# An eight-step recurrence with its state x kept in SBUF by GpSimd, in place of sums of x on TensorE

## The chip, the cores and the metric

The program runs on one core of a Trainium2 chip (trn2). The metric is the device time in microseconds (us) of one launch. The kernel before took 2627.17 us, the median of 3 runs that lie between 2618.97 and 2627.64 us.

## What is computed

The reference is a chain of four layers on x of shape (4, 1024, 128), all in float32: a causal attention layer that holds a small recurrence, a mixture of eight experts, a selective scan, and a second attention. The change touches the recurrence in the first layer:

```python
ctx = attn.reshape(b * s, d)
xs = _ln(x, g1, b1).reshape(b * s, d)
vs = jnp.zeros_like(xs)

def step(carry, _):
    xs, vs = carry
    u = jnp.tanh(ctx @ w_ctx + xs @ w_x + b_inl)
    vn = vs + DT * (u - xs - vs)
    xn_ = xs + DT * vn
    return ((xn_, vn), None)
(xs, vs), _ = jax.lax.scan(step, (xs, vs), None, length=NUM_ITERS)
x = x + xs.reshape(b, s, d)
```

NUM_ITERS is 8 and DT is 0.1. There are 4096 rows of 128 values. The kernel carries g = v / 0.1. In exact arithmetic a step is g_s = tanh(...) + 0.9 g_(s-1) - x_s and x_(s+1) = x_s + 0.01 g_s.

## The kernel before

The program is a row of stages with a barrier between them. The stage of interest (lines 907 to 1079) comes third, behind the projections and the first attention. It works with the 128 features on the partitions and the 4096 rows along the free axis, cut into chunks of 512 columns. A hardware loop runs twice (`TR` = 2); a trip holds four chunks (`C` = 4), so that the chunks of a trip hide each other's latency. Each chunk owns two banks of PSUM, `g_bank[c][0]` and `g_bank[c][1]`.

A trip does, in this order: load, normalise and project the attention output; a layer norm (helpers `norm_pe`, `norm_act`, `norm_dve`, lines 169 to 206) that leaves x_0 in `G_XS`; the eight steps; the addition of x_8 to the residual `G_XA`; a second norm; the feed-forward; a third norm. Each engine runs its own list of instructions in order, written by hand, and waits on semaphores. No planner or scheduler is involved.

The steps before the change, each of them over the chunks 0 to 3:

- TensorE, line 972, adds `W_STEP` (0.01 w_x) times `G_GV` (g) to bank 0, which so always holds ctx w_ctx + x_s w_x. Line 974 adds `MINUS_STEP` (-0.01 times the identity) times g to bank 1, which so holds -x_(s+1). Line 967 starts bank 1 with -x_0.
- ScalarE, line 1010, takes the tanh of bank 0 into `G_TT`.
- VectorE, line 1052, forms 0.9 g + tanh in place in `G_TT`; line 1044 (`velocity`) adds bank 1 and gives the new g. Step 0 has g = tanh - x_0 in line 1048. After the last step line 1061 subtracts bank 1 from the residual.
- GpSimd only makes three constant matrices at the start of the stage (lines 1075 to 1077).

A float32 matmul of 128x512 is issued twice and so has two records in the trace. A slot below means one chunk of one step; a trip has 32 slots, 28 of them after step 0.

Of the kernel before, what the change touches and what calls it, by code (L numbers as in the profile page):

```python
# [67 lines left out]
def build(nc, a, out):  # L68
# [12 lines left out]
    with ExitStack() as ctx:  # L81
# [55 lines left out]
        def chunks(slot):  # L137

            return [work[:, slot, c * CH:(c + 1) * CH] for c in range(2)]
# [672 lines left out]
        with nc.Block() as block:  # L812
# [82 lines left out]
            def _(pool):  # L895
                with pool.Fori(0, B) as b:
# [11 lines left out]
        TR = B * S // CH // C  # L908
        G_SQ, G_RSTD, G_NRM, G_CTX, G_XA = (chunks(2 * i) + chunks(2 * i + 1) for i in range(5))
        G_XS, G_GV, G_TT = (chunks(k) + chunks(k + 1) for k in (10, 14, 16))  # L910
        W_STEP, MINUS, MINUS_STEP = (work[:, 20, i * P:(i + 1) * P] for i in range(3))
        G_OL = chunks(18) + chunks(19)
        G_DEN = [v_tok[:, c * CH:(c + 1) * CH] for c in range(C)]
        G_HID = [work[:, 10 + 2 * c:12 + 2 * c, :].rearrange("p a n -> p (a n)").rearrange("p (m n) -> p m n", m=4)
                 for c in range(C)]
# [1 line left out]
        g_tiles = (G_SQ, G_RSTD, [g_bank[c][0] for c in range(C)], [g_bank[c][1] for c in range(C)])  # L917
        ln = norm_sems("g_norm")
        g_ol = [sem(f"g_ol{c}") for c in range(C)]
        cs = {k: sem("g_" + k) for k in ("den_log", "den_inv", "ol", "att", "ctx", "xa", "rec", "tanh", "pull", "vel", "minus_x", "xa2", "ffh", "gelu",  # L920
                                         "ffy", "xa3", "xr1", "consts")}
        M = FF // P

# [3 lines left out]
        with nc.Block() as block:  # L927
# [13 lines left out]

            @block.tensor
            def _(pe):
                pe.wait_ge(cs["consts"], 3)
                with pe.Fori(0, TR) as t:
                    n = t * C + 1

                    def lnv(i):
                        return t * (3 * C) + C * i + 1

                    def ready(s, value):
                        return lambda e, c: e.wait_ge(s, value + c)


                    for c in range(C):
                        pe.wait_ge(cs["ol"], n + c)
                        pe.wait_ge(cs["xr1"], n + c)
                        nc.tensor.matmul(g_bank[c][1], w["out_w"][:, :], G_OL[c], start=True, stop=True).then_inc(cs["att"], 1)
                    norm_pe(pe, ln, lnv(0), G_XA, ready(cs["xa"], n), tiles=g_tiles)


                    for c in range(C):
                        pe.wait_ge(ln["affine"], t * (2 * C) + 1 + c)
                        nc.tensor.matmul(g_bank[c][0], w["w_ctx"][:, :], G_CTX[c], start=True, stop=False)
                        nc.tensor.matmul(g_bank[c][0], w["w_x"][:, :], G_XS[c], start=False,
                                         stop=True).then_inc(cs["rec"], 1)
                        nc.tensor.matmul(g_bank[c][1], MINUS, G_XS[c], start=True, stop=True)
                    for s in range(STEPS):
                        for c in range(C):
                            pe.wait_ge(cs["vel"], t * (C * STEPS) + C * s + c + 1)  # L970
                            if s + 1 < STEPS:
                                nc.tensor.matmul(g_bank[c][0], W_STEP, G_GV[c], start=False, stop=True,  # L972
                                                 skip_group_check=True).then_inc(cs["rec"], 1)
                            nc.tensor.matmul(g_bank[c][1], MINUS_STEP, G_GV[c], start=False, stop=True,
                                             skip_group_check=True).then_inc(cs["minus_x"], 1)
                    norm_pe(pe, ln, lnv(1), G_XA, ready(cs["xa2"], n), tiles=g_tiles)

                    for m in range(M):
                        for c in range(C):
                            if m == 0:  # L980
                                pe.wait_ge(ln["affine"], t * (2 * C) + C + 1 + c)
                            else:
                                pe.wait_ge(cs["gelu"], t * (C * M) + C * (m - 1) + c + 1)
                            nc.tensor.matmul(g_bank[c][0], w["ff_w1"][:, m * P:(m + 1) * P], G_NRM[c], start=True,
                                             stop=True).then_inc(cs["ffh"], 1)
                    for c in range(C):
                        pe.wait_ge(cs["gelu"], t * (C * M) + C * (M - 1) + c + 1)
                        for m in range(M):
                            mm = nc.tensor.matmul(g_bank[c][1], w["ff_w2"][:, m, :], G_HID[c][:, m, :], start=(m == 0),
                                                  stop=(m == M - 1))  # L990
                        mm.then_inc(cs["ffy"], 1)
                    norm_pe(pe, ln, lnv(2), G_XA, ready(cs["xa3"], n), tiles=g_tiles)

            @block.scalar
            def _(act):
                with act.Fori(0, TR) as t:
                    def lnv(i):
                        return t * (3 * C) + C * i + 1

                    act.preload_act_table_set("natural_log_exp_and_others")  # L1000
                    for c in range(C):
                        act.wait_ge(g_ol[c], t * 32 + 32)
                        nc.scalar.activation(G_DEN[c], G_DEN[c], ACT.Ln).then_inc(cs["den_log"], 1)
                        act.wait_ge(cs["den_log"], t * C + c + 1)
                        nc.scalar.activation(G_DEN[c], G_DEN[c], ACT.Exp, scale=-1.0).then_inc(cs["den_inv"], 1)
                    norm_act(act, ln, lnv(0), tiles=g_tiles)
                    for s in range(STEPS):
                        for c in range(C):
                            act.wait_ge(cs["rec"], t * (C * STEPS) + C * s + c + 1)
                            nc.scalar.activation(G_TT[c], g_bank[c][0], ACT.Tanh, bias=col("b_inl")).then_inc(cs["tanh"], 1)  # L1010
                    act.preload_act_table_set("natural_log_exp_and_others")
                    norm_act(act, ln, lnv(1), tiles=g_tiles)
                    for m in range(M):
                        for c in range(C):
                            act.wait_ge(cs["ffh"], t * (C * M) + C * m + c + 1)
                            nc.scalar.activation(G_HID[c][:, m, :], g_bank[c][0], ACT.Gelu,
                                                 bias=col("ff_b1", m)).then_inc(cs["gelu"], 1)
                    act.preload_act_table_set("natural_log_exp_and_others")
                    norm_act(act, ln, lnv(2), tiles=g_tiles)

            @block.vector
            def _(dve):
                dve.sem_inc(cs["xr1"], C)
                with dve.Fori(0, TR) as t:
# [14 lines left out]


                    def velocity(s, c):
                        dve.wait_ge(cs["pull"], t * (C * (STEPS - 1)) + C * (s - 1) + c + 1)
                        dve.wait_ge(cs["minus_x"], t * (C * STEPS) + C * (s - 1) + c + 1)
                        nc.vector.tensor_tensor(G_GV[c], G_TT[c], g_bank[c][1], ALU.add).then_inc(cs["vel"], 1)

                    for c in range(C):
                        dve.wait_ge(cs["tanh"], t * (C * STEPS) + c + 1)
                        nc.vector.tensor_tensor(G_GV[c], G_TT[c], G_XS[c], ALU.subtract).then_inc(cs["vel"], 1)
                    for s in range(1, STEPS):
                        for c in range(C):  # L1050
                            dve.wait_ge(cs["tanh"], t * (C * STEPS) + C * s + c + 1)
                            nc.vector.scalar_tensor_tensor(out=G_TT[c], in0=G_GV[c], scalar=0.9, in1=G_TT[c], op0=ALU.mult,
                                                           op1=ALU.add).then_inc(cs["pull"], 1)
                            if c:
                                velocity(s, c - 1)
                            elif s > 1:
                                velocity(s - 1, C - 1)
                    velocity(STEPS - 1, C - 1)
                    for c in range(C):
                        dve.wait_ge(cs["minus_x"], t * (C * STEPS) + C * STEPS - C + 1 + c)  # L1060
                        nc.vector.tensor_tensor(G_XA[c], G_XA[c], g_bank[c][1], ALU.subtract).then_inc(cs["xa2"], 1)
                    norm_dve(dve, ln, lnv(1), G_NRM, "g2", "b2", tiles=g_tiles)
                    for c in range(C):
                        dve.wait_ge(cs["ffy"], n + c)
# [8 lines left out]
            @block.gpsimd  # L1073
            def _(pool):
                pool.tensor_scalar(W_STEP, w["w_x"][:, :], 0.01, None, ALU.mult).then_inc(cs["consts"], 1)
                pool.tensor_scalar(MINUS, w["ident"][:, :], -1.0, None, ALU.mult).then_inc(cs["consts"], 1)
                pool.tensor_scalar(MINUS_STEP, w["ident"][:, :], -0.01, None, ALU.mult).then_inc(cs["consts"], 1)

        end_phase()

# [1106 lines left out]
```

## Time and profile before

| | |
|---|---|
| median of 3 runs | 2627.17 us |
| lowest and highest | 2618.97 and 2627.64 us |
| the profiled execution, own time | 2627.72 us |
| its span, first to last instruction | 2625.9 us |
| TensorE / VectorE / ScalarE / GpSimd busy | 80% / 71% / 57% / 25% of the span |
| mean granted TensorE clock | 0.894 of full speed |
| first trip's steps, first tanh to last tanh | 649.17 to 703.32 us |
| second trip's steps, first tanh to last tanh | 774.19 to 828.34 us |

The span leaves out 1.8 us of the launch. The busy shares are averages over stages with different limits; for a change in one stage the rows of that stage count. In a timeline a row gives the start, the time it covers, the engine, the line, the output and the inputs, and in square brackets the idle time of the engine ahead of it with what ended it. Rows of one kind that follow each other closely are merged (x2, x4).

### The profile page before, as it was taken

What the parts mean: (1) busy time and instruction counts of PE and PEld (TensorE: products, weight loads), DVE (VectorE), ACT (ScalarE), POOL (GpSimd) and SP (SyncE); (2) the same over time, 40 slices, a digit from 0 to 9 for tenths busy, and PEclk for the clock granted to TensorE, in tenths of its full rate; (3) what the DMA queues carried; (4) which work ended last, traced back from release to release, by engine and by line L of the source; (5) the groups of instructions that cost most, each with busy time, mean ns of one, the idle gap of its engine ahead of it and who ended that gap; (6) DMA issues with size and microseconds to landing.
All of it is one profiled execution on the core that took longest, in us unless ns stands there. A gap on an engine that the chain in (4) does not pass through costs nothing. (4 is left out here: it accounts for less than half of the span.)

```text
span 2625.9 us, 37919 instructions
## 1 busy us (share of the span) xinstructions
PE 2101.3 (80%) x13707; PEld 813.3 (31%) x13707; DVE 1852.9 (71%) x2994; ACT 1490.5 (57%) x2123; POOL 657.1 (25%) x889
## 2 busy tenths in 40 slices
PE   4489999986989748477878878873899999999975
PEld 2133333332434438123323333320222222222212
DVE  3478888872646325168777787864899999999943
ACT  4326666665455426155455544532577777777774
POOL 0100000000000064457776677752000000000000
PEclk8669999998999869689888888885899999999996
DMA  4531111113000012111222222212010101010003
GB/s 122 155 115 61 48 45 61 48 32 115 0 0 0 0 53 63 29 57 61 77 75 62 65 78 75 81 56 71 7 44 25 43 25 43 26 42 27 28 25 87
DMA packets 126770, 139.63 MB, mean 53 GB/s; under 512 B 31160, under 2 KB 88344, under 8 KB 126240
## 3 DMA queue, kind: packets, MB, share of 16 engines
q1 hardware_dynamic: 124544, 133.10, 16.9%
q0 software_dynamic: 2048, 4.20, 0.5%
q8 instruction: 107, 1.75, 0.3%
q14 instruction: 71, 0.58, 0.1%
HBM read 82.81 MB, written 52.82 MB: 52 GB/s over the span
## 5 line engine op out<-in xcount | busy, mean ns | idle before, releaser
L607 DVE TENSOR_REDUCE m_cat<-ps 128x1 f32<-128x512 f32 (+3 forms) x1824 | 1041.5, 628 | 123.8 <-PE ps L486 72.9
L580 ACT ACTIVATE work<-ps 128x1024 f32<-128x1024 f32 (+3 forms) x896 | 785.5, 932 | 384.8 <-PE ps L516 223.4
L486 PE MATMUL ps<-work 50*128 50x512 bf16 (+3 forms) x1792 | 509.3, 376 | 142.3 <-DMA work<-scratch_q 61.6
L547 PE MATMUL ps<-work 128*32 128x512 f32 (+3 forms) x3584 | 439.5, 562 | 0.8 <-ACT work L580 0.5
L1926 POOL TENSOR_TENSOR work<-work 128x512 f32<-128x512 f32 x256 | 326.2, 1280 | 97.2 <-DVE work L1823 93.0
L486 PEld LDWEIGHTS ps<-work 50*128 50x128 bf16 x1792 | 134.0, 93 | 676.7 <-DVE m_cat L607 520.3
L516 PE MATMUL ps<-work 53*128 53x512 bf16 (+3 forms) x1792 | 283.3, 359 | 21.6 <-ACT work L580 14.0
L1573 PE MATMUL ps<-work,w_ident 128*128 128x512 f32 x512 | 275.8, 666 | 1.5 <-DVE w_W L1830 1.0
L1703 ACT ACTIVATE ps<-work,a_neg 128x512 f32<-128x512 f32 x256 | 174.5, 687 | 131.0 <-DVE work L1823 130.6
L628 POOL CAST m_parts<-m_neg 40x128 bf16<-40x128 f32 x48 | 13.7, 285 | 884.2 <-DVE m_neg L619 884.2
L1811 DVE TENSOR_TENSOR work<-work,ps 128x1024 f32<-128x1024 f32 x128 | 154.0, 1203 | 47.2 <-PE ps L1565 38.9
L1823 DVE TENSOR_TENSOR_SCAN work<-ps,small,work 128x512 f32<-128x512 f32 x128 | 160.1, 1272 | 38.1 <-issue 22.0
L1823 DVE TENSOR_TENSOR_SCAN work<-ps,work 128x512 f32<-128x512 f32 x128 | 152.0, 1211 | 35.9 <-issue 23.0
L1573 PEld LDWEIGHTS ps<-work,w_ident 128*128 128x128 f32 x512 | 109.2, 217 | 146.3 <-issue 123.1
L516 PEld LDWEIGHTS ps<-work 53*128 53x128 bf16 x1792 | 90.4, 95 | 97.5 <-ACT work L580 59.0
L1511 PE MATMUL ps<-w_W,w_ff_w 128*128 128x512 f32 x128 | 72.3, 697 | 31.8 <-POOL w_W L1904 31.2
L493 PE MATMUL ps<-w_mask_qk_h,w_ident_h 64*128 64x64 bf16 (+1 forms) x1024 | 96.0, 211 | 0.0
L547 PEld LDWEIGHTS ps<-work 128*32 128x32 f32 x3584 | 71.3, 108 | 79.3 <-issue 56.1
L1565 PE MATMUL ps<-bc_parts,w_bc_sel 96*128 96x512 bf16 x128 | 51.9, 406 | 49.2 <-DVE work L1811 48.1
L1236 ACT ACTIVATE work<-ps,work 128x128 f32<-128x128 f32 x156 | 44.5, 368 | 69.8 <-PE ps L1197 69.8
L1010 ACT ACTIVATE work<-ps,w_cols 128x512 f32<-128x512 f32 x64 | 44.0, 687 | 65.7 <-PE ps L972 57.7
L185 ACT ACTIVATE work<-ps 128x512 f32<-128x512 f32 x48 | 28.7, 597 | 92.3 <-PE ps L173 92.3
(298 smaller groups left out, 2494.3 us busy)
## 6 DMA issues: line engine op xcount, KB each, us to landing
work<-scratch_c SPq DMA_DIRECT2D x128, 256.0 KB, 3.2
scratch_o<-work SPq DMA_DIRECT2D x64, 256.0 KB, 2.2
work<-scratch_k SPq DMA_DIRECT2D x128, 100.0 KB
work<-scratch_q SPq DMA_DIRECT2D x128, 100.0 KB
scratch_q<-work SPq DMA_DIRECT2D x48, 128.0 KB, 2.4
scratch_k<-work SPq DMA_DIRECT2D x48, 128.0 KB, 2.4
scratch_q<-w_W SPq DMA_DIRECT2D x48, 128.0 KB, 2.8
scratch_k<-w_W SPq DMA_DIRECT2D x48, 128.0 KB, 2.7
```

The lines of the kernel that those rows point to most:

```text
L486: mm = nc.tensor.matmul(dst2[par][:, 0:width], q_cols(p, 2 * pr + par, qt * P, P)[rows, :], KP[p][rows, pr, half * CH:half * CH + width], ...
L493: mm = nc.tensor.matmul(dst2[par][:, at:width], w["ident_h"][rows, part, :], w["mask_qk_h"][rows, part, 64 * part:P], start=False, stop=pa ...
L516: mm = nc.tensor.matmul(SB[pr][:, par, off:CH], KP[p][rows, pr, kc * P:(kc + 1) * P], q_cols(p, 2 * pr + par, qh * CH + off, CH - off)[row ...
L547: mm = nc.tensor.matmul(OB[32 * j:32 * j + 32, off:CH], VP[p][:, kc, j, :], src, start=(kc == 0), stop=(kc == lastk[qh]))
L580: nc.scalar.activation(EB[slot_at[n]][pr][:, :, off:CH], SB[pr][:, :, off:CH], ACT.Exp, scale=SCALE).then_inc(sems["exp_done"], 1)
L607: nc.vector.tensor_reduce(dst, SA[bank_at(gi, i, par) % 3][:, 0:width], AX.X, ALU.max).then_inc(sems["scores1_read"], 1)
L1511: mm = nc.tensor.matmul(M2, W_TAP[tap // 2][:, tap % 2, o, :], P_PAD[:, tap:tap + CH], start=(tap == 0), stop=(tap == KC - 1))
L1573: nc.tensor.matmul(Y[i], w["ident"][:, :], HC[n % 3][:, i, :], start=(k == 0), stop=(k == DS - 1)).then_inc(cs["y_sum"], 1)
L1703: nc.scalar.activation(DA[i], DL[u % 2][:, i, :], ACT.Exp, scale=a_neg[:, i * DS + k:i * DS + k + 1]).then_inc(cs["da"], 1)
L1811: nc.vector.tensor_tensor(DBU[k % 2], DU[u % 2], rows, ALU.mult).then_inc(cs["dbu"], 1)
L1823: nc.vector.tensor_tensor_scan(HS[k % 2][:, i, :], DA[i], DBU[k % 2][:, i, :], first, ALU.mult, ALU.add).then_inc(cs["scan"], 1)
L1926: nc.gpsimd.tensor_tensor(HC[n % 3][:, i, :], HS[k % 2][:, i, :], CR[n % 4], ALU.mult).then_inc(cs["hc"], 1)
```

## The change

GpSimd now keeps x in SBUF: two sets of tiles, `G_X[0]` (= `G_XS`) and `G_X[1]`, are written in turn. ScalarE forms 0.01 g in `G_DX` (line 1010 of the changed kernel, in `change`) and GpSimd adds it to x (line 1099). VectorE forms `G_Q` = 0.89 g_s - x_s (line 1059, `rest`), which is 0.9 g_s - x_(s+1), ahead of the next tanh; after the tanh only `G_TT + G_Q` is left (line 1053). TensorE loses lines 967 and 974, and two of three constants are gone. `G_DX` and `G_Q` lie in the tiles of the norm, `G_SQ` and `G_RSTD`. The residual now gets x_8 from SBUF (line 1075).

```diff
-        W_STEP, MINUS, MINUS_STEP = (work[:, 20, i * P:(i + 1) * P] for i in range(3))
+        W_STEP = work[:, 20, 0:P]
+        G_X = [G_XS, chunks(12) + chunks(13)]
+        G_DX, G_Q = G_SQ, G_RSTD
...
-                pe.wait_ge(cs["consts"], 3)
+                pe.wait_ge(cs["consts"], 1)
...
-                        nc.tensor.matmul(g_bank[c][1], MINUS, G_XS[c], start=True, stop=True)
-                    for s in range(STEPS):
+                    for s in range(STEPS - 1):
                         for c in range(C):
                             pe.wait_ge(cs["vel"], t * (C * STEPS) + C * s + c + 1)
-                            if s + 1 < STEPS:
-                                nc.tensor.matmul(g_bank[c][0], W_STEP, G_GV[c], start=False, stop=True,
-                                                 skip_group_check=True).then_inc(cs["rec"], 1)
-                            nc.tensor.matmul(g_bank[c][1], MINUS_STEP, G_GV[c], start=False, stop=True,
-                                             skip_group_check=True).then_inc(cs["minus_x"], 1)
+                            nc.tensor.matmul(g_bank[c][0], W_STEP, G_GV[c], start=False, stop=True,
+                                             skip_group_check=True).then_inc(cs["rec"], 1)
...
+                    def change(s, c):
+                        at = t * (C * STEPS) + C * s + c
+                        act.wait_ge(cs["vel"], at + 1)
+                        if s:
+                            act.wait_ge(cs["x"], at - C + 1)
+                        nc.scalar.mul(G_DX[c], G_GV[c], 0.01).then_inc(cs["dx"], 1)
+
                     for s in range(STEPS):
                         for c in range(C):
+                            if s:
+                                change(s - 1, c)
                             act.wait_ge(cs["rec"], t * (C * STEPS) + C * s + c + 1)
                             nc.scalar.activation(G_TT[c], g_bank[c][0], ACT.Tanh, bias=col("b_inl")).then_inc(cs["tanh"], 1)
+                    for c in range(C):
+                        change(STEPS - 1, c)
...
                     def velocity(s, c):
-                        dve.wait_ge(cs["pull"], t * (C * (STEPS - 1)) + C * (s - 1) + c + 1)
-                        dve.wait_ge(cs["minus_x"], t * (C * STEPS) + C * (s - 1) + c + 1)
-                        nc.vector.tensor_tensor(G_GV[c], G_TT[c], g_bank[c][1], ALU.add).then_inc(cs["vel"], 1)
-
+                        dve.wait_ge(cs["tanh"], t * (C * STEPS) + C * s + c + 1)
+                        dve.wait_ge(cs["rest"], t * (C * (STEPS - 1)) + C * (s - 1) + c + 1)
+                        nc.vector.tensor_tensor(G_GV[c], G_TT[c], G_Q[c], ALU.add).then_inc(cs["vel"], 1)
+
+                    def rest(s, c):
+                        dve.wait_ge(cs["vel"], t * (C * STEPS) + C * s + c + 1)
+                        if s:
+                            dve.wait_ge(cs["x"], t * (C * STEPS) + C * (s - 1) + c + 1)
+                        nc.vector.scalar_tensor_tensor(out=G_Q[c], in0=G_GV[c], scalar=0.89, in1=G_X[s % 2][c], op0=ALU.mult,
+                                                       op1=ALU.subtract).then_inc(cs["rest"], 1)
+
+                    for s in range(STEPS):
+                        for c in range(C):
+                            if s:
+                                velocity(s, c)
+                            else:
+                                dve.wait_ge(cs["tanh"], t * (C * STEPS) + c + 1)
+                                nc.vector.tensor_tensor(G_GV[c], G_TT[c], G_XS[c], ALU.subtract).then_inc(cs["vel"], 1)
+                            if c and s + 1 < STEPS:
+                                rest(s, c - 1)
+                        if s + 1 < STEPS:
+                            rest(s, C - 1)
                     for c in range(C):
...
-                        dve.wait_ge(cs["minus_x"], t * (C * STEPS) + C * STEPS - C + 1 + c)
-                        nc.vector.tensor_tensor(G_XA[c], G_XA[c], g_bank[c][1], ALU.subtract).then_inc(cs["xa2"], 1)
+                        dve.wait_ge(cs["x"], t * (C * STEPS) + C * STEPS - C + 1 + c)
+                        nc.vector.tensor_tensor(G_XA[c], G_XA[c], G_X[STEPS % 2][c], ALU.add).then_inc(cs["xa2"], 1)
...
-                pool.tensor_scalar(MINUS, w["ident"][:, :], -1.0, None, ALU.mult).then_inc(cs["consts"], 1)
-                pool.tensor_scalar(MINUS_STEP, w["ident"][:, :], -0.01, None, ALU.mult).then_inc(cs["consts"], 1)
+                with pool.Fori(0, TR) as t:
+                    for s in range(STEPS):
+                        for c in range(C):
+                            at = t * (C * STEPS) + C * s + c
+                            pool.wait_ge(cs["dx"], at + 1)
+                            if s + 1 < STEPS:
+                                pool.wait_ge(cs["rest"], t * (C * (STEPS - 1)) + C * s + c + 1)
+                            if s:
+                                pool.wait_ge(cs["x"], at - C + 1)
+                            nc.gpsimd.tensor_tensor(G_X[(s + 1) % 2][c], G_X[s % 2][c], G_DX[c], ALU.add).then_inc(cs["x"], 1)
```

How VectorE's list changes, in the middle of the steps. Before (L1052 is 0.9 g + tanh, L1044 the velocity, with an input in PSUM, `ps`; `work` is SBUF):

```order
L1052 SCALAR_TENSOR_TENSOR work<-work 128x512
L1042 ISA
L1044 TENSOR_TENSOR work<-work,ps 128x512
L1051 REGISTER_ALU
L1052 SCALAR_TENSOR_TENSOR work<-work 128x512
```

In the changed kernel (L1053 is the velocity, L1059 `rest`), from the third chunk of a step on:

```order
L1053 TENSOR_TENSOR work<-work 128x512
L1059 SCALAR_TENSOR_TENSOR work<-work 128x512
L1051 REGISTER_ALU
L1052 REGISTER_ALU
L1053 TENSOR_TENSOR work<-work 128x512
L1059 SCALAR_TENSOR_TENSOR work<-work 128x512 x2
```

The count per chunk is two in both. The velocity now has both inputs in SBUF, and `rest` of a chunk stands behind the velocity of the next one.

How ScalarE's list changes, from the end of step 0 into step 1. Before, only L1010 (the tanh) stands here, four to a step. In the changed kernel L1017 is the tanh and L1010 is 0.01 g:

```order
L1017 ACTIVATE work<-ps,w_cols 128x512
L1010 ACTIVATE work<-work 128x512
L1016 REGISTER_ALU
L1017 ACTIVATE work<-ps,w_cols 128x512
L1010 ACTIVATE work<-work 128x512
L1016 REGISTER_ALU
L1017 ACTIVATE work<-ps,w_cols 128x512
```

And at the end of the steps:

```order
L1017 ACTIVATE work<-ps,w_cols 128x512
L1010 ACTIVATE work<-work 128x512 x4
L1020 ACT_TABLE_LOAD
```

The first 0.01 g stands behind the four tanh of step 0, the last four behind the last tanh and ahead of the table load.

## Rows read from the trace of the kernel before

**Rows 1.** The page: span, busy time of each engine
```profile
span 2625.9 us, 37919 instructions
PE 2101.3 (80%) x13707; PEld 813.3 (31%) x13707; DVE 1852.9 (71%) x2994; ACT 1490.5 (57%) x2123; POOL 657.1 (25%) x889
```

**Rows 2.** Windows: stretch, busy of PE PEld DVE ACT POOL, PEclk, DMA share, GB/s
```profile
658.00:704.00 46.00, 46.00 (x109) 20.38 (x108) 33.90 (x53) 18.54 (x27) 0.00 (x0) 1.00 0.00 1
```

**Rows 3.** Waits, 655 to 705 us: who waited for whom, total, times, longest
```profile
ACT work L1010 <- PE ps L972: 28.8, 28, 1.0
```

**Rows 4.** Timeline, 671 to 675.5 us: one slot on TensorE, between two tanh
```profile
672.42 0.69 ACT L1010 ACTIVATE work<-ps,w_cols 128x512 f32<-128x512 f32 x1 [1.03 <-PE ps L972]
...
673.08 1.02 PE L972 MATMUL ps<-work 128*128 128x512 f32 x2
...
673.93 1.02 PE L974 MATMUL ps<-work 128*128 128x512 f32 x2
...
674.13 0.69 ACT L1010 ACTIVATE work<-ps,w_cols 128x512 f32<-128x512 f32 x1 [1.03 <-PE ps L972]
```

**Rows 5.** Groups by form, 655 to 706 us: busy, mean ns | idle before
```profile
L974 PE MATMUL ps<-work 128*128 128x512 f32 x61 | 30.7, 593 | 0.0
L972 PE MATMUL ps<-work 128*128 128x512 f32 x56 | 28.6, 592 | 0.0
...
L1052 DVE SCALAR_TENSOR_TENSOR work<-work 128x512 f32<-128x512 f32 x28 | 19.4, 693 | 13.2 <-ACT work L1010 13.2
L1044 DVE TENSOR_TENSOR work<-work,ps 128x512 f32<-128x512 f32 x28 | 19.0, 680 | 0.0
```

**Rows 6.** Timeline, 640 to 690 us: first velocity and fourth tanh of step 0
```profile
649.89 0.69 DVE L1048 TENSOR_TENSOR work<-work 128x512 f32<-128x512 f32 x1 [0.73 <-ACT work L1010]
...
655.25 0.69 ACT L1010 ACTIVATE work<-ps,w_cols 128x512 f32<-128x512 f32 x1 [1.89 <-PE ps L965]
```

**Rows 7.** Timeline, 703 to 712 us: the end of the steps, first trip
```profile
703.32 0.69 ACT L1010 ACTIVATE work<-ps,w_cols 128x512 f32<-128x512 f32 x1 [1.03 <-PE ps L972]
...
705.84 2.48 DVE L1061 TENSOR_TENSOR work<-work,ps 128x512 f32<-128x512 f32 x4
...
707.41 3.60 PE L173 MATMUL ps<-work,w_centre_w 128*128 128x512 f32 x8
...
709.99 0.19 PEld L173 LDWEIGHTS ps<-work,w_centre_w 128*128 128x128 f32 x1 [0.24 <-issue]
```

**Rows 8.** One line, ScalarE from SBUF to SBUF: duration ns min/median/max
```profile
L196 ACT ACTIVATE work<-work x48: 629/630/632, 29.5 to 2616.6; 128x512 f32<-128x512 f32 x48
```

**Rows 9.** Timeline, 1126 to 1145 us, selective scan: GpSimd beside VectorE, both inputs SBUF
```profile
1126.75 2.48 POOL L1909 TENSOR_TENSOR work<-work 128x512 f32<-128x512 f32 x2 [24.24 <-ACT work L1688]
...
1129.19 3.12 POOL L1914 TENSOR_TENSOR work<-work 128x512 f32<-128x512 f32 x2
1129.56 1.63 DVE L1799 SCALAR_TENSOR_TENSOR bc_parts<-w_W,w_cols 96x512 bf16<-96x512 bf16 x1
```

**Rows 10.** Timeline, 1188 to 1198 us: the same pair of lines, next chunk
```profile
1192.54 0.86 DVE L1799 SCALAR_TENSOR_TENSOR bc_parts<-w_W,w_cols 96x512 bf16<-96x512 bf16 x1
1192.81 2.93 POOL L1914 TENSOR_TENSOR work<-work 128x512 f32<-128x512 f32 x2
```

**Rows 11.** One line, VectorE, all eight: duration ns min/median/max
```profile
L1799 DVE SCALAR_TENSOR_TENSOR bc_parts<-w_W,w_cols x8: 734/848/1634, 1129.6 to 1677.1; 96x512 bf16<-96x512 bf16 x8
```

**Rows 12.** Timeline, 1141 to 1145 us: GpSimd beside VectorE with a PSUM input
```profile
1142.28 1.26 POOL L1926 TENSOR_TENSOR work<-work 128x512 f32<-128x512 f32 x1
1143.11 1.20 DVE L1811 TENSOR_TENSOR work<-work,ps 128x1024 f32<-128x1024 f32 x1
```

**Rows 13.** The costliest groups of the page: GpSimd's addition-like instruction, all 256
```profile
L1926 POOL TENSOR_TENSOR work<-work 128x512 f32<-128x512 f32 x256 | 326.2, 1280 | 97.2 <-DVE work L1823 93.0
```

**Rows 14.** Windows, columns as in rows 2: TensorE's clock ahead of the steps
```profile
625.00:646.00 21.00, 14.79 (x25) 4.75 (x26) 9.97 (x15) 10.53 (x18) 0.00 (x0) 0.79 0.64 191
```

**Rows 15.** Timeline, 880 to 960 us: four norm matmuls after an idle TensorE
```profile
882.13 5.76 PE L173 MATMUL ps<-x_res,w_centre_w 128*128 128x512 f32 x8 [6.76 <-PEq L96]
```

More of the change, by code:

```diff
@@ L919, in build @@
         g_ol = [sem(f"g_ol{c}") for c in range(C)]
-        cs = {k: sem("g_" + k) for k in ("den_log", "den_inv", "ol", "att", "ctx", "xa", "rec", "tanh", "pull", "vel", "minus_x", "xa2", "ffh", "gelu",
+        cs = {k: sem("g_" + k) for k in ("den_log", "den_inv", "ol", "att", "ctx", "xa", "rec", "tanh", "rest", "vel", "dx", "x", "xa2", "ffh", "gelu",
                                          "ffy", "xa3", "xr1", "consts")}
@@ L1041, in velocity @@
                     def velocity(s, c):
-                        dve.wait_ge(cs["pull"], t * (C * (STEPS - 1)) + C * (s - 1) + c + 1)
-                        dve.wait_ge(cs["minus_x"], t * (C * STEPS) + C * (s - 1) + c + 1)
-                        nc.vector.tensor_tensor(G_GV[c], G_TT[c], g_bank[c][1], ALU.add).then_inc(cs["vel"], 1)
-                    for c in range(C):
-                        dve.wait_ge(cs["tanh"], t * (C * STEPS) + c + 1)
-                        nc.vector.tensor_tensor(G_GV[c], G_TT[c], G_XS[c], ALU.subtract).then_inc(cs["vel"], 1)
@@ L1049, in _ @@
[L1049 to L1057, printed above, removed]
@@ L1058, in _ @@
-                    velocity(STEPS - 1, C - 1)
-                    for c in range(C):
-                        dve.wait_ge(cs["minus_x"], t * (C * STEPS) + C * STEPS - C + 1 + c)
-                        nc.vector.tensor_tensor(G_XA[c], G_XA[c], g_bank[c][1], ALU.subtract).then_inc(cs["xa2"], 1)
+                        dve.wait_ge(cs["tanh"], t * (C * STEPS) + C * s + c + 1)
+                        dve.wait_ge(cs["rest"], t * (C * (STEPS - 1)) + C * (s - 1) + c + 1)
+                        nc.vector.tensor_tensor(G_GV[c], G_TT[c], G_Q[c], ALU.add).then_inc(cs["vel"], 1)
```

## Prediction

> **What bounds the kernel now.** I read the page first [rows 1]: TensorE is the busiest engine of the whole and GpSimd the idlest. That says little about this stage, so I went on to the windows of the steps [rows 2]: from 658 to 704 us TensorE is busy for all 46.00 us at full clock (1.00, its level of 2.4 GHz), VectorE for 33.90, ScalarE for 18.54, GpSimd for nothing. The waits say the same [rows 3]: ScalarE waits 28 times in a trip for the matmul of line 972, 28.8 us together, some 1.03 us each. The timeline gives the price [rows 4]: from one tanh to the next 674.13 - 672.42 = 1.71 us pass, and line 972 and line 974 take turns at 673.93 - 673.08 = 0.85 us each, 0.86 in the mean. So a slot costs two matmuls, 1.72 us, and the 28 slots of a trip run from the fourth tanh at 655.25 [rows 6] to the last at 703.32 us [rows 7]: 48.07 us, or 1.717 each. VectorE's two instructions take 0.693 and 0.680 us [rows 5] and fit beneath that. TensorE sets the pace, and half of what it does there is the sum of x.
>
> **The change, part by part.** All for one trip; the second one repeats it.
>
> 1. *Lines 967 and 974 go.* TensorE's share of a slot falls from 1.72 to 0.86 us. By itself that could give back up to 28 x 0.86 = 24 us, if nothing else took over. At the start there is a sure piece: three matmuls of line 967 stand ahead of the fourth chunk's first tanh, which so starts at 655.25 - 3 x 0.86 = 652.7 us. The two constants that go (GpSimd, start of the stage) are hidden: the loads of the stage come later than they do. Worth nothing, and nothing if that cover were gone, as TensorE waits for the first load anyhow.
>
> 2. *ScalarE gets a second instruction per slot*, 0.01 g. The nearest row is its activation from SBUF to SBUF, 0.63 us [rows 8]. With the tanh of 0.69 that makes at most 1.32 us a slot: below today's 1.72. It stands ahead of the next tanh in ScalarE's list, so it would hold up that tanh if its own wait (the chunk's velocity, and the x of a step earlier) were late. If x is late, ScalarE waits with it, and everything behind it.
>
> 3. *VectorE keeps two instructions per slot*, 0.69 us each at most. Alone that is 1.38 us a slot. What changes is their operands. Before, the velocity has one input in PSUM; now both it and `rest` read two tiles of SBUF.
>
> 4. *GpSimd gets 32 additions* of 128x512. The same form elsewhere has a mean of 1.28 us over 256 [rows 13] and 1.26 where nothing disturbs it [rows 12]; I take 1.27. Alone this would be the longest of a slot, 1.27 us and still under 1.72.
>
> 5. *VectorE and GpSimd side by side.* The trace of before has few such pairs, and the rows differ sharply. Where VectorE's instruction has an input in PSUM, neither is slowed: 1.26 us and 1.20 us, half overlapped [rows 12]. Where it has two inputs in SBUF they take turns. Line 1799 needs 0.73 us at its shortest and took 1.63 at its longest [rows 11]: that one started at 1129.56, 0.37 us into an addition of GpSimd, and ended at 1131.19 us, 0.74 us behind the point 1129.19 + 1.26 = 1130.45 at which that addition would end. And GpSimd paid as well: two such instructions took 3.12 us [rows 9] against 2.48 for two undisturbed ones [rows 9], 0.64 more; in another chunk, where line 1799 had started 0.27 us ahead of them, 2.93 us [rows 10], 0.45 more. So one VectorE instruction with two SBUF inputs adds 0.45 to 0.64 us to what GpSimd does. I take the middle, 0.55. Lower ends for it: 0.41, if the undisturbed pair is put at 2 x 1.26; and zero, by rows 12. Upper end: its whole length, 0.69.
>
> The Trainium skill, SBUF — State Buffer, section "SBUF: two separate sides", has a rule that speaks against this change: a VectorE instruction with two SBUF inputs and a GpSimd instruction that reads SBUF need the same pair of ports, and whichever starts first has it for the whole instruction while the other blocks. Rows 9 to 11 agree in direction (the 1.63 us and the 3.12 us); taken at its word it would charge the full length, the case priced as the first rival below.
>
> **The sum.** While GpSimd adds, the two engines take turns, so their time adds up. GpSimd's first addition waits for the first 0.01 g, which stands behind the four tanh of step 0: 652.7 + 0.69 + 0.63 = 654.0 us. From there lie in line 32 additions x 1.27 = 40.6 us and VectorE's instructions: 28 velocities (steps 1 to 7), 25 of the 28 `rest` (three of step 0 are over by then) and the 4 additions to the residual, 57 x 0.55 = 31.4 us. The last addition to the residual ends at 654.0 + 72.0 = 726.0 us, where before it ended at 705.84 + 2.48 = 708.3 [rows 7]. A slot in the middle costs 1.27 + 2 x 0.55 = 2.37 us in place of 1.72. Behind that: before, the fourth matmul of the next norm had to wait for line 974 and started at 709.99 us [rows 7]; now TensorE is free and it starts at once, at 726.1. That is 16.1 us later. TensorE, busy for 0.86 of 2.37 us, may stand at half clock there: the same four matmuls took 5.76 us after an idle stretch [rows 15] against 3.60 [rows 7], 2.2 more, and the norm has two such bursts; but they now come at the pace of the additions, so I charge 1 us and keep 0 and 4.3 as ends. The four 0.01 g of the last step and the table load behind them lie under GpSimd's last additions; with that cover gone the load would cost its 1.3 us.
>
> So a trip gets 17.1 us longer, the two 34 us. The sum is made on the profiled execution, which ran 2627.7 us, 0.6 above the median: 2661.9 there, **2661 us** as a median, 1.3% slower. With 0.41 in place of 0.55 a trip gains back 8.0 us and 1 for the clock: 2643. With 0.69 and 4.3 us for the clock it loses 8.0 + 3.3 more: 2684.
>
> **The rivals.**
>
> *Each engine keeps the other out for the whole length of its instruction.* A slot is then 1.27 + 2 x 0.69 = 2.65 us, and a trip 57 x 0.14 = 8 us longer than in the sum: 2677 us; with 0.1 us at each of the 32 additions in which neither runs, and the colder clock, 2690. For it: line 1799 behind an addition took its whole length, 0.74 us, from that addition's end. Against it: GpSimd's pairs grew by less than 0.73 both times. This is the section of the Trainium skill taken at its word (SBUF — State Buffer, "SBUF: two separate sides").
>
> *They hardly disturb each other* and the kernel gets faster. GpSimd alone sets the pace then: 654.0 + 32 x 1.27 + 0.69 = 695.3 us for the last addition to the residual, and the fourth norm matmul starts 14.6 us earlier than now; less 1 us of clock, 13.6 a trip, 2600 us. For it: rows 12, and that lines 1799 and 1914 are another dtype and another count of partitions than these. Against it: nothing in rows 12 reads two tiles of SBUF. The point from which it decides: where a VectorE instruction costs the pair less than 0.55 - 17.1 / 57 = 0.25 us, the change gains.
>
> *TensorE's clock takes the gain.* Without any contention TensorE would be busy for 0.86 of 1.27 us, 68%, and in a stretch at 70% the granted clock was 0.79 in the mean [rows 14]. At half clock (its level of 1.2 GHz) a matmul takes 1.72 us, just today's slot, and the time stays at about 2627 us. Against it: that stretch begins with a long idle time.
>
> That the change doesn't do what it says is no rival here: the lists of instructions show lines 967 and 974 gone and 32 additions a trip on GpSimd.
>
> **How the numbers follow.** A measurement of this kernel can tell about 0.5% (13 us) from no change. The forecast has 0.67, the whole-length rival 0.18, the undisturbed one 0.10, the clock 0.05. The first two are slower, together 0.85; the third faster, 0.10; the fourth the same, 0.05. The predicted time is the forecast's, 2661 us. The range runs from the forecast's low end, 2643, to the upper end of the first rival, 2690; I add 2 us for the runs' spread: 2641 to 2692. The last two rivals, 0.15, are left out.
>
> **What would show it.** Right: in the steps, GpSimd's addition means well over 1.27 us and VectorE's instructions above 0.69 us, some near 1.9 (0.69 plus most of an addition); tanh to tanh near 2.4 us; TensorE busy for less than half of the stretch; ScalarE and TensorE both waiting on VectorE. Wrong: additions at 1.27 us beside undisturbed VectorE instructions (second rival, slot near 1.3); TensorE busy throughout at a clock near 0.5 (third); a slot over 2.6 us (first). A step of the sum is wrong if the first addition does not start some 0.7 us after the fourth tanh ends, or if the norm behind the steps takes over 3 us longer than before.

## The result and the profile after

The changed kernel takes 2652.94 us (median of 6 runs, 2641.93 to 2658.12) against 2624.62 us for the kernel before (median of 6): 28.3 us slower, a ratio of 1.010 with a 95% interval of 1.0077 to 1.0122. 2661 us was forecast, slower with a chance of 0.85. Its profiled execution ran 2652.28 us with a span of 2650.5.

The windows of the steps, first trip, with the columns of [rows 2]:

```profile
658.00:704.00 46.00, 30.46 (x41) 8.90 (x39) 46.00 (x41) 23.58 (x40) 33.50 (x21) 0.73 0.00 1
```

Where TensorE was busy throughout [rows 2], VectorE now is: 46.00 us of 46. But it handles only 41 instructions in that time, at 0.69 us of work each. The rest of its busy time is waiting that the profile counts as busy. The waits of the same stretch (655 to 715 us) answer to [rows 3]:

```profile
PEld ps L972 <- DVE work L1053: 42.1, 24, 3.7
...
ACT work L1017 <- PE ps L972: 14.8, 19, 1.5
POOL work L1099 <- DVE work L1059: 14.3, 18, 1.2
ACT work L1010 <- DVE work L1053: 13.6, 11, 2.1
```

Everybody waits for VectorE: TensorE and ScalarE for the velocity (L1053), GpSimd for `rest` (L1059). The timeline of one slot shows why (start, time, engine, line):

```profile
658.90 0.68 DVE L1053 TENSOR_TENSOR work<-work 128x512 f32<-128x512 f32 x1
659.06 1.65 POOL L1099 TENSOR_TENSOR work<-work 128x512 f32<-128x512 f32 x1 [0.63 <-DVE work L1059]
659.50 1.75 DVE L1059 SCALAR_TENSOR_TENSOR work<-work 128x512 f32<-128x512 f32 x1
...
661.18 0.68 DVE L1053 TENSOR_TENSOR work<-work 128x512 f32<-128x512 f32 x1
661.34 1.65 POOL L1099 TENSOR_TENSOR work<-work 128x512 f32<-128x512 f32 x1 [0.63 <-DVE work L1059]
661.78 1.75 DVE L1059 SCALAR_TENSOR_TENSOR work<-work 128x512 f32<-128x512 f32 x1
```

The addition of GpSimd starts 0.16 us into the velocity and takes 1.65 us, 0.39 more than its 1.26 [rows 12]. `rest` starts meanwhile, takes 1.75 us and ends at 661.25, 0.54 us behind the addition's end at 660.71; the next addition starts at 661.34, 0.63 us behind that end. One slot is 661.18 - 658.90 = 2.28 us: 1.26 for the addition, 0.39 for the velocity and 0.63 for `rest`, or 0.51 for each of the two in the mean. The four slots of a step differ, but 2.28 is their mean too: the first addition of the next step starts at 668.16 us, (668.16 - 659.06) / 4 = 2.28. The two engines take turns. The same over the whole first trip, groups by form, 646 to 722 us:

```profile
L1099 POOL TENSOR_TENSOR work<-work 128x512 f32<-128x512 f32 x32 | 53.2, 1676 | 45.5 <-ACT work L1010 31.1 <-DVE work L1059 14.3
...
L1053 DVE TENSOR_TENSOR work<-work 128x512 f32<-128x512 f32 x28 | 35.5, 1291 | 0.0
L1059 DVE SCALAR_TENSOR_TENSOR work<-work 128x512 f32<-128x512 f32 x28 | 33.5, 1216 | 0.0
```

VectorE's 56 instructions took 0.693 and 0.680 us before [rows 5] and 1.22 and 1.29 now. The timeline of the end answers to [rows 7]:

```profile
708.58 0.69 ACT L1017 ACTIVATE work<-ps,w_cols 128x512 f32<-128x512 f32 x1 [0.23 <-PE ps L972]
709.12 10.01 POOL L1099 TENSOR_TENSOR work<-work 128x512 f32<-128x512 f32 x6 [0.63 <-DVE work L1059]
...
716.26 4.63 DVE L1075 TENSOR_TENSOR work<-work 128x512 f32<-128x512 f32 x4
...
718.06 6.25 PE L173 MATMUL ps<-work,w_centre_w 128*128 128x512 f32 x8 [9.52 <-DVE work L1075]
...
724.15 3.60 PE L176 MATMUL ps<-work,w_mean_w 128*128 128x512 f32 x8
```

Part of the debt is paid after the last tanh: from its start to the last addition to the residual 720.89 - 708.58 = 12.3 us pass, where there were 5.0 [rows 7]. From the first tanh (646.75 us; 649.17 before) to the second matmul of the norm (L176, 724.15; 710.84 before) a trip went from 61.7 to 77.4 us, 15.7 longer. Twice that is 31.4 us, and the whole stage grew from 259.2 us (622.9 to 882.1) to 290.5 (620.0 to 910.5). The span grew by only 24.6: the unchanged stages were 6.7 us shorter in this execution, less than the 8.7 us by which the three runs of the kernel before differ.

### The profile page after: what moved, and what is told of

Read it like the earlier page. It is cut to its first block and busy times, and to the rows that moved or that the text cites. A ratio compares the mean times of both kernels' runs of the same rounds, so it can differ in the third digit from the quotient of the medians.

```text
span 2650.5 us, 37978 instructions
## 1 busy us (share of the span) xinstructions
PE 2069.4 (78%) x13563; PEld 786.5 (30%) x13563; DVE 1916.5 (72%) x2994; ACT 1523.9 (57%) x2187; POOL 762.4 (29%) x951
## 3 DMA queue, kind: packets, MB, share of 16 engines
q8 instruction: 106, 1.74, 0.3%
## 5 line engine op out<-in xcount | busy, mean ns | idle before, releaser
L1948 POOL TENSOR_TENSOR work<-work 128x512 f32<-128x512 f32 x256 | 326.2, 1281 | 97.1 <-DVE work L1845 92.9
L1099 POOL TENSOR_TENSOR work<-work 128x512 f32<-128x512 f32 x64 | 106.3, 1677 | 133.0 <-ACT work L1010 104.4
L972 PE MATMUL ps<-work 128*128 128x512 f32 x112 | 78.3, 834 | 38.7 <-DVE work L1053 38.6
```

What stands on the lines that cost most here:

```text
L1099: nc.gpsimd.tensor_tensor(G_X[(s + 1) % 2][c], G_X[s % 2][c], G_DX[c], ALU.add).then_inc(cs["x"], 1)
L1948: nc.gpsimd.tensor_tensor(HC[n % 3][:, i, :], HS[k % 2][:, i, :], CR[n % 4], ALU.mult).then_inc(cs["hc"], 1)
```

## The experiments

**Which operands.** The first two kernels keep every instruction, its place and its waits, and move operands only. One puts Q into the PSUM bank that the change left free:

```diff
-        G_DX, G_Q = G_SQ, G_RSTD
+        G_DX, G_Q = G_SQ, [g_bank[c][1] for c in range(C)]
```

> The changed kernel with one thing moved: Q lies in the free PSUM bank, so that the velocity reads one tile of SBUF and one of PSUM; instructions, order and waits are the same. Taking turns (VectorE's instructions with two SBUF inputs and GpSimd's additions exclude each other): only rest and the residual's addition still cost GpSimd 0.51 us each, 29 of them a trip in place of 57, so a slot of 1.26 + 0.51 = 1.77 us in place of 2.28, 14 us less a trip, about 2625 us. Rival, the waits: it is the new chain of waits (rest behind the next velocity, x behind rest) that costs, whatever memory the operands are in: no change, 2653. Rival, the colder clock of TensorE: no change, 2653.

Measured: 2630.88 us, a ratio of 1.0016 to the kernel before (1.0005 to 1.0027). Of the 28 us 24 are back (each kernel against the kernel before in its own rounds), by the place of one operand; about 2625 was expected. The timeline, where `ps` stands for Q:

```profile
674.59 0.67 DVE L1053 TENSOR_TENSOR work<-work,ps 128x512 f32<-128x512 f32 x1
...
674.75 1.27 POOL L1099 TENSOR_TENSOR work<-work 128x512 f32<-128x512 f32 x1 [0.64 <-DVE ps L1059]
675.18 1.40 DVE L1059 SCALAR_TENSOR_TENSOR ps<-work 128x512 f32<-128x512 f32 x1
...
676.50 0.68 DVE L1053 TENSOR_TENSOR work<-work,ps 128x512 f32<-128x512 f32 x1
```

The addition beside a velocity takes 1.27 us again. `rest`, which still reads two tiles of SBUF though it writes PSUM, still waits for it (1.40). The slot is 1.91 us and not 1.77, because the two shares are not equal: the 0.39 us of the velocity are gone, but the next addition still waits 0.64 us for `rest`, and the expectation had put 0.51 on each. Three of the four slots of a step are of this kind, the fourth takes 1.60: 1.83 us in the mean.

The other takes `rest`'s first input from PSUM as well:

```diff
-                        nc.vector.scalar_tensor_tensor(out=G_Q[c], in0=G_GV[c], scalar=0.89, in1=G_X[s % 2][c], op0=ALU.mult,
+                        nc.vector.scalar_tensor_tensor(out=G_Q[c], in0=G_Q[c], scalar=0.89, in1=G_X[s % 2][c], op0=ALU.mult,
```

> As the kernel with Q in PSUM, and rest reads Q in place of g as its first input, so that neither instruction of VectorE in a slot reads two tiles of SBUF (the recurrence that it computes is another one: rest leaves out g). Taking turns: nothing is left to exclude GpSimd but the residual's addition; GpSimd sets the pace, a slot of 1.27 to 1.4 us, additions of 1.26 us each, 26 us less a trip than the changed kernel: about 2600. Rival, the waits: 2653. Rival, the colder clock: TensorE has 0.86 to 1.72 us a slot, so not under 2620.

Measured: 2604.16 us, ratio 0.9917 (0.9901 to 0.9934). The groups:

```profile
L1099 POOL TENSOR_TENSOR work<-work 128x512 f32<-128x512 f32 x32 | 39.4, 1290 | 31.6 <-ACT work L1010 31.6
...
L1059 DVE SCALAR_TENSOR_TENSOR ps<-ps,work 128x512 f32<-128x512 f32 x28 | 19.1, 694 | 0.1
L1053 DVE TENSOR_TENSOR work<-work,ps 128x512 f32<-128x512 f32 x28 | 18.3, 679 | 0.0
```

In the steps nobody blocks anybody: 1.29, 0.694 and 0.679 us side by side. The chain of waits is the changed kernel's, so it was not the cause; it falls as a rival. This is the second rival of the prediction made true, and it gives about what was worked out for it (2600).

**Without GpSimd.** The sum of x goes to VectorE; ScalarE's `change` and GpSimd's loop are gone:

```diff
+                    def state(s, c):
+                        dve.wait_ge(cs["vel"], t * (C * STEPS) + C * s + c + 1)
+                        nc.vector.scalar_tensor_tensor(out=G_X[(s + 1) % 2][c], in0=G_GV[c], scalar=0.01, in1=G_X[s % 2][c],
+                                                       op0=ALU.mult, op1=ALU.add).then_inc(cs["x"], 1)
```

> The changed kernel with the sum of x on VectorE (x + 0.01 g in one instruction) and nothing on GpSimd and no second instruction on ScalarE: three VectorE instructions a slot, all with two SBUF inputs. Taking turns: without GpSimd nothing blocks them, 0.61 to 0.69 us each, a slot of 1.85 to 1.95 us, faster than with GpSimd's help: about 2630. Rival, VectorE's operands (two SBUF inputs slow by themselves): its instructions stay at 1.2 us and more in the mean and the time rises over 2680. Rival, the colder clock: 2653.

Measured: 2628.41 us, ratio 1.0012 (1.0001 to 1.0023). The groups of the steps:

```profile
L1060 DVE SCALAR_TENSOR_TENSOR work<-work 128x512 f32<-128x512 f32 x32 | 22.4, 702 | 0.0
...
L1055 DVE SCALAR_TENSOR_TENSOR work<-work 128x512 f32<-128x512 f32 x28 | 19.6, 701 | 0.0
L1049 DVE TENSOR_TENSOR work<-work 128x512 f32<-128x512 f32 x28 | 19.0, 703 | 0.0
```

Two inputs in SBUF cost VectorE nothing by themselves (0.70 us). It does half as much again, alone, and the kernel is some 25 us faster than with GpSimd's help.

**TensorE's clock.** The changed kernel with a matmul more per slot, from constants, that nobody reads:

```diff
+                            nc.tensor.matmul(g_bank[c][1], W_STEP, w["W1"][:, 0, :], start=True, stop=True)
```

> The changed kernel with one more matmul a slot on TensorE into the free PSUM bank, from constants and read by nobody, so that TensorE is busy as before the change. Taking turns: the slot stays at 2.28 us, GpSimd's additions at 1.65 us; only the clock is higher and the norm behind the steps gets 2 to 3 us shorter a trip: 2647 to 2653. Rival, the colder clock: most of the loss comes back, 2635 or less.

Measured: 2654.72 us, ratio 1.0111 (1.0089 to 1.0134). The windows:

```profile
658.00:704.00 46.00, 37.93 (x83) 15.15 (x81) 46.00 (x40) 25.04 (x41) 33.70 (x21) 0.96 0.00 1
```

The granted clock is 0.96 where it was 0.73, and nothing came back; in the timeline the additions start at 659.24, 661.51 and 663.79 us, the same 2.28 apart. The rival of the clock falls for the steps. The 2 to 3 us a trip that were expected back in the norm behind the steps did not come: its four matmuls took 5.95 us (6.25 in the changed kernel). The windows say why, first the changed kernel, then this one:

```profile
714.00:722.00 8.00, 3.94 (x5) 1.71 (x6) 6.88 (x6) 3.26 (x5) 5.13 (x4) 0.50 0.00 0
```

```profile
714.00:722.00 8.00, 3.73 (x5) 1.53 (x6) 7.09 (x6) 3.14 (x4) 5.34 (x4) 0.50 0.00 0
```

Between the last matmul of the steps and the first of the norm TensorE stands idle in both (9.52 and 8.66 us), and in both the granted clock, 1.00 from 709 to 712 us, is 0.50 when the norm starts. The additional matmuls lifted the clock of the steps and left that of the norm as it was.

**The size.** GpSimd adds only the first 256 columns of a tile; the rest of x is left out:

```diff
-                            nc.gpsimd.tensor_tensor(G_X[(s + 1) % 2][c], G_X[s % 2][c], G_DX[c], ALU.add).then_inc(cs["x"], 1)
+                            nc.gpsimd.tensor_tensor(G_X[(s + 1) % 2][c][:, 0:CH // 2], G_X[s % 2][c][:, 0:CH // 2], G_DX[c][:, 0:CH // 2], ALU.add).then_inc(cs["x"], 1)
```

> The changed kernel with GpSimd adding only the first 256 of 512 columns of each tile (the rest of x stays as it was, so another recurrence is computed). Size of the cost: in the traces an addition of 512 columns takes 1.26 us and one of 1024 takes 2.12, so 0.83 us for 256. Taking turns: a slot is 0.83 + 2 x 0.51 = 1.85 us in place of 2.28, 14 us less a trip: about 2626. Rival, no exclusion but a fixed price for each meeting of the two engines: VectorE's long instructions stay at 1.75 us and the time stays over 2640.

Measured: 2615.92 us, ratio 0.9974 (0.996 to 0.9988), 10 us under what was expected. The direction is that of taking turns; the size of the half addition was wrong. The timeline:

```profile
672.68 1.11 POOL L1099 TENSOR_TENSOR work<-work 128x256 f32<-128x256 f32 x1 [1.23 <-DVE work L1059]
...
674.42 1.11 POOL L1099 TENSOR_TENSOR work<-work 128x256 f32<-128x256 f32 x1 [0.63 <-ACT work L1010]
```

A slot is 1.74 us, which leaves 1.74 - 2 x 0.51 = 0.72 for an addition of 256 columns, not the 0.83 that came from a line through 512 and 1024. VectorE's longest `rest` fell from 1.76 to 1.22 us, by the same 0.54 us (1.26 - 0.72). So VectorE waits for the addition, and the rival of a fixed price for each meeting falls.

**Two ways to gain.** In the kernel before, one chunk of four has its x summed on VectorE, GpSimd stays idle:

```diff
-                            nc.tensor.matmul(g_bank[c][1], MINUS_STEP, G_GV[c], start=False, stop=True,
-                                             skip_group_check=True).then_inc(cs["minus_x"], 1)
+                            if c < C - 1:
+                                nc.tensor.matmul(g_bank[c][1], MINUS_STEP, G_GV[c], start=False, stop=True,
+                                                 skip_group_check=True).then_inc(cs["minus_x"], 1)
...
+                    def state(s):
+                        dve.wait_ge(cs["vel"], t * (C * STEPS) + C * s + C)
+                        nc.vector.scalar_tensor_tensor(out=G_XS[C - 1], in0=G_GV[C - 1], scalar=0.01, in1=G_XS[C - 1], op0=ALU.mult,
+                                                       op1=ALU.add).then_inc(cs["st"], 1)
```

> The kernel before the change with the sum of x moved from TensorE to VectorE for one chunk of four, GpSimd left idle. TensorE then has 7 matmuls for 4 slots, 6.0 us in place of 6.9, VectorE 9 instructions of 0.61, 5.5 us. If TensorE's matmuls set the pace of the steps before the change, a slot falls from 1.72 to 1.50 us in the mean: 6 to 7 us less a trip, 2613. Rival, in the order of the lists the longer chunk holds up the others: no gain, 2627 or more.

Measured: 2611.72 us, ratio 0.9959 (0.9947 to 0.9972). TensorE is busy for all 32.00 us from 658 to 690 and handles 76 matmul records there, as many as before. The four slots of a step take 6.00 us (tanh to tanh, 655.23 to 661.23), 7 matmuls of 0.86, where they took 6.87, 8 of them. So TensorE's matmuls did set the pace before the change.

The other keeps GpSimd and gives each VectorE instruction of a slot one input in PSUM. GpSimd holds 100 x, so that it can add g itself, and ScalarE writes 0.89 g into the free bank:

```diff
-                        nc.scalar.mul(G_DX[c], G_GV[c], 0.01).then_inc(cs["dx"], 1)
+                        nc.scalar.mul(G_Q[c], G_GV[c], 0.89).then_inc(cs["dx"], 1)
...
+                        nc.vector.scalar_tensor_tensor(out=G_Q[c], in0=G_X[s % 2][c], scalar=-0.01, in1=G_Q[c], op0=ALU.mult,
+                                                       op1=ALU.add).then_inc(cs["rest"], 1)
...
+                            nc.gpsimd.tensor_tensor(G_X[(s + 1) % 2][c], G_X[s % 2][c], G_GV[c], ALU.add).then_inc(cs["x"], 1)
```

> GpSimd keeps 100 x in SBUF and adds g to it; ScalarE writes 0.89 g into the free PSUM bank; rest and velocity each read one tile of SBUF and one of PSUM; the recurrence is the right one. Taking turns: additions of 1.26 us and VectorE instructions of 0.69 us side by side, a slot of 1.3 to 1.4 us, some 12 us less a trip than before the change, at a colder TensorE: 2600 to 2610, faster than both. Rival, the waits (the velocity now waits for the addition of the step before): a slot of 1.7 us or more, 2625 or over.

Measured: 2604.02 us, ratio 0.9925 (0.9907 to 0.9943): 20 us under the kernel before and 49 under the changed one. The velocity now also waits for the addition of the step before, `rest` stands right ahead of it, and the rival by these waits (2625 or over) did not come. The timeline:

```profile
674.13 0.69 ACT L1018 ACTIVATE work<-ps,w_cols 128x512 f32<-128x512 f32 x1 [0.20 <-PE ps L972]
674.21 0.69 DVE L1061 SCALAR_TENSOR_TENSOR ps<-work,ps 128x512 f32<-128x512 f32 x1
...
674.99 0.69 DVE L1053 TENSOR_TENSOR work<-work,ps 128x512 f32<-128x512 f32 x1
675.51 0.69 ACT L1018 ACTIVATE work<-ps,w_cols 128x512 f32<-128x512 f32 x1 [0.20 <-PE ps L972]
```

A slot is 1.38 us, and both VectorE instructions take 0.69 beside GpSimd's additions of 1.26 to 1.28 us. Only where VectorE reads two tiles of SBUF in this kernel too, in the velocities of step 0 and in the addition to the residual, do the additions beside it take 1.54 to 1.72 us. By the timeline VectorE's own two instructions now set the pace, 0.78 us from `rest` to the velocity that waits for it and 0.60 to the next `rest`; no run tested that.

## Why the prediction was right, point by point

- *What bounds before.* Right: one chunk less for TensorE's sum of x gave 12.5 us (2624.18 before in those rounds), and the slots shrank by the matmul that is gone.
- *The two engines take turns.* Right, and shown: the place of operands alone, with the same instructions and waits, moves the time from 2652.94 to 2630.88 and 2604.16 us; without GpSimd VectorE's instructions are short again. What of the hardware they share was only read in the Trainium skill (SBUF — State Buffer, "SBUF: two separate sides"); the runs show the exclusion, and for whom it holds.
- *The start.* The first addition was put 654.0 - 649.17 = 4.8 us behind the first tanh; it came at 651.64 - 646.75 = 4.9.
- *The term of 57 x 0.55.* Slightly too large. The slot of 2.28 us gives 0.51 in the mean. With it, and 1.26 for an addition, 651.64 + 32 x 1.26 + 57 x 0.51 = 721.0 us, against a measured end of 720.89. That this comes so close is partly luck, because the shares are not equal: 0.39 us for a velocity and 0.63 for `rest` in the middle, and in the last six additions, with one instruction of VectorE to each, 10.01 / 6 - 1.26 = 0.41. From the first tanh to that end 76.8 us were forecast and 74.1 measured.
- *The norm behind the steps.* Too small. The wait from the last addition to the residual to line 176 was put at 2.0 us with the charge for the clock and took 724.15 - 720.89 = 3.3. What was mis-sized is the charge for the clock. Without it the forecast was 1.0 us, so the charge should have been 2.3 and not 1. TensorE runs the norm at a granted clock of 0.50 (its level of 1.2 GHz) until 723 us: ScalarE's readings of its results start 721.88 - 720.17 = 1.71 us apart, where they were 710.18 - 709.33 = 0.85 before. The last two additions to the residual start only 0.61 us apart, so the matmuls queue: the fourth, which was to start at once behind the last addition, starts at 723.29 us, 2.4 behind it. No run gave this norm its full clock, so the size is read from the trace alone.
- *The sum.* 17.1 us a trip forecast, 15.7 measured in the trace (31.4 for both); 28.3 by the medians. The difference to the 34 forecast is the share of a VectorE instruction, 57 x 0.04 x 2 = 4.6 us, and GpSimd's 0.01 x 64 = 0.6, less 1.3 x 2 for the norm; the last 3 us are within the spread of the runs.
- *The rival of whole lengths*, 2677 us, was too dear: a slot would be 2.65 us, and it was 2.28. In the mean 0.69 - 0.51 = 0.18 us of a VectorE instruction costs the slot nothing. The Trainium skill (SBUF — State Buffer, "SBUF: two separate sides") says that whoever starts first keeps the other out for its whole instruction; the trace agrees in that each waits for the other, and not in the full price.
- *What would show it.* The additions' mean of 1.68 us and TensorE and ScalarE waiting for VectorE came as named. VectorE's long instructions took 1.75 us where some near 1.9 were named, and from tanh to tanh it was 2.28 us in the middle where 2.4 was named; over all 28 slots it was 2.08, as the first ones are shorter and part of the debt is paid behind the last tanh. "TensorE busy for less than half" did not come: 30.46 of 46.00 us. Its 41 matmul records there took 0.74 us each at a mean clock of 0.73; at the 0.46 us of the filled kernel (37.93 / 83, clock 0.96) they would take 19 us.

## What to carry to other kernels

Before work is given to an idle GpSimd, look at what VectorE reads meanwhile: in these kernels an instruction of VectorE with two inputs in SBUF and an addition of GpSimd followed each other, so that most of their times added up, while with one input in PSUM they ran side by side. A free PSUM bank as the home of one operand of each instruction, with the recurrence rewritten to suit, turned a loss of 28 us into a gain of 20, and x stayed on GpSimd. And a VectorE that is busy for 100% may be waiting: divide the busy time by the count and compare with the same form elsewhere.

## What was not expected of the hardware

- It is the inputs that matter, not the output: `rest` writing PSUM with two inputs in SBUF waited as before (up to 1.81 us), and writing PSUM with one input in each did not (0.694). The velocity shows the same for an output in SBUF: 1.29 us with both inputs in SBUF, 0.68 with one in PSUM.
- Where the engines take turns a VectorE instruction of 0.69 us costs 0.51 in the mean. Three in a row on VectorE take 0.60 each in the kernel without GpSimd (673.01, 673.62, 674.22 us), so that part of each instruction always lies beside its neighbour.
- On GpSimd an instruction with two inputs takes 1.26 us for 512 columns and 2.12 for 1024 (line 1939 before). An addition of 256 comes out at 0.72, an estimate from the slot of 1.74 us, as none of them ran undisturbed (0.97 us at the shortest). By it the first 256 of the 512 columns cost more than the second, and time and columns aren't in proportion.
- The turns don't always alternate. In the kernel where neither instruction of a slot reads two tiles of SBUF, the additions to the residual still do, and the first of them (L1075) took 4.17 us, 693.32 to 697.49:

```profile
689.56 7.38 POOL L1099 TENSOR_TENSOR work<-work 128x512 f32<-128x512 f32 x6
...
693.32 5.98 DVE L1075 TENSOR_TENSOR work<-work 128x512 f32<-128x512 f32 x4 [2.97 <-POOL work L1099]
```

It started 0.09 us into an addition and waited for that one and two more; the last ends at 696.95. The second trip shows the same 4.17. With only Q in PSUM, L1075 got in behind a single addition each time (1.73 and 1.75 us). What decides this no run shows.
